# Start-up of a masked matmul chain: first column block masked without centring, another order of the first two blocks, third block in two halves of columns

### What is the reference?

```python
def _layernorm(x, eps=1e-5):
    m, v = mean(x, -1), var(x, -1)
    return (x - m) / sqrt(v + eps)

# x: (1, 16384, 4096) f32; layer A: 4096 x 4096 weight, masked in blocks of 32 x 32
block_mask = mask.reshape(128, 32, 128, 32).sum(axis=(1, 3)) > 0
w = weight * repeat(repeat(block_mask, 32, 0), 32, 1)
x = x + _layernorm(einsum('bsk,nk->bsn', _layernorm(x), w))

# layer B: base matmul, 28 experts of rank 8, the two best per token
h = _layernorm(x)
base, logits = h @ base_W.T, h @ gate_W.T
p = softmax(top2(logits))                      # the other 26 experts get 0
low = einsum('nd,erd->ner', h, lora_A) * (p * 2.0)
x = x + _layernorm(base + einsum('ner,eor->no', low, lora_B))
```

### What does the change do?

The first block is multiplied by its mask alone, in two halves of its rows (`first_masked`), and its column means come from 32 matmuls with ones over the masked block. The mean is taken off the results: VectorE adds column mean times row sum to each result of block 0 in PSUM (`c_cr`), and ScalarE evicts it after that. Token tile 1 is loaded behind mask pieces 4 to 7 and block 1; 202 matmuls on ones, whose result isn't used, run while those pieces land (`fill`). Block 1 runs behind one or two tiles of block 0. Block 2 is laid out, loaded and masked in two halves of 128 columns; eight token tiles pass over one half, then over the other. Its first half is loaded right behind token tile 15, ahead of mask pieces 10 and 11; block 3 is loaded in two halves between mask pieces.

```diff
+HW = NW // 2
+HALVED = 2
...
-FIRST = """k0 0.0 n0 1.0 n1 2.0 3.0 n2 0.1 4.0 n3 1.1 5.0 n4 2.1 6.0 n5 3.1 7.0 n6 4.1 8.0
-n7 5.1 9.0 n8 6.1 10.0 n9 7.1 11.0 n10 8.1 12.0 n11 9.1 13.0 n12 10.1 14.0 n13
-11.1 15.0 n14 12.1 n15 13.1 14.1 15.1 0.2 1.2 2.2 3.2 4.2 5.2 6.2 7.2 8.2 9.2
-10.2 11.2 12.2 13.2 14.2 15.2 0.3 1.3 2.3 3.3 4.3 5.3 6.3 7.3 8.3 9.3 10.3 11.3
-12.3 13.3 14.3 15.3""".split()
+FIRST = """k0 0.0 n0 w0 0.1 1.0 n1 2.0 n2 3.0 1.1 n3 4.0 2.1 n4 5.0 3.1 n5 6.0 4.1 n6 7.0 5.1
+n7 8.0 6.1 n8 9.0 7.1 n9 10.0 8.1 n10 11.0 9.1 n11 12.0 10.1 n12 13.0 11.1 n13
+14.0 12.1 n14 15.0 13.1 n15 14.1 15.1""".split()
...
@@ -126,11 +126,17 @@
     for word in FIRST:
         if word[0] == "k":
             yield "cw", JA[0], [0]
+        elif word[0] == "w":
+            yield "fill", None, [0]
         elif word[0] == "n":
             yield "mn", None, [int(word[1:])]
         else:
             t, c = word.split(".")
             yield "a", JA[int(c)], [int(t)]
+    yield "a", JA[2], G0
+    yield "a", JA[2], G1
+    for t in ALL:
+        yield "a", JA[3], [t]
...
                     self.unit_free.append([("ev", ev)])
-                    if job is JA[0]:
-                        self.unit_free[-1].append(("xs", t + 1))
...
-    wtn = np.stack([wp[j // 2][:, :, j % 2 * NW:(j % 2 + 1) * NW]
+    wtn = np.stack([wp[j // 2][:, :, j % 2 * NW:(j % 2 + 1) * NW].reshape(128, 32 * NW)
                     for j in range(1, NARROW)])
+    wtn[1] = wtn[1].reshape(128, 32, 2, HW).transpose(0, 2, 1, 3).reshape(128, 32 * NW)
...
-    wsum = reg[:, 0:1024].bitcast(F32)
-    whi = reg[:, 1024:1280]
-    wlo = reg[:, 1280:1536]
-    cwb = reg[:, 2048:2560].bitcast(F32)
+    cwb = misc[:, 8448:8960].bitcast(F32)
...
+    def masked_at(item, half=1):
+
+        if item == 0:
+            return 1 + half
+        if item == 1:
+            return 3
+        if item == HALVED:
+            return 4 + half
+        return item + 3
...
             def mask_of(q0, n):
                 for q in range(q0, q0 + n):
-                    if q in (8, 9):
-                        g.wait_ge(c_wm, 1)
                     if q >= 10:
...
+            def columns_half(c, h):
+
+                z = slice(4096 * h, 4096 * (h + 1))
+                g.dma_start(wslot(c)[:, z], wtn[c - 1][:, z]
+                            ).then_inc(s_n2b if c == HALVED and h else s_n[c], 16)
...
@@ -534,21 +555,27 @@
             first_half(0)
             first_half(1)
             token_rows(0)
-            token_rows(1)
             mask_of(4, 4)
             columns(1)
-            for t in range(2, NT - 2):
+            for t in range(1, NT - 3):
                 token_rows(t)
-            mask_of(8, 2)
+            mask_of(8, 1)
+            token_rows(NT - 3)
+            mask_of(9, 1)
             token_rows(NT - 2)
             token_rows(NT - 1)
+            columns_half(2, 0)
             mask_of(10, 2)
-            columns(2)
-            mask_of(12, 4)
-            columns(3)
-            mask_of(16, 8)
+            columns_half(2, 1)
+            mask_of(12, 2)
+            columns_half(3, 0)
+            mask_of(14, 2)
+            columns_half(3, 1)
+            mask_of(16, 2)
             a_piece(JA[4], 0)
+            mask_of(18, 2)
             a_piece(JA[4], 1)
+            mask_of(20, 4)
             mask_of(24, 8)
             a_piece(JA[5], 0)
             made = 32
...
                 if kind == "a":
-                    pe.wait_ge(c_wm, item + 1)
...
                 elif kind == "cw":
 
                     pe.wait_ge(c_on, 1)
-                    pe.wait_ge(c_ws, 1)
-                    wait_bank(pe, u)
-                    pe.matmul(bank(u)[:, 0:NW], ones[:], whi, start=True, stop=False)
-                    pe.matmul(bank(u)[:, 0:NW], ones[:], wlo, start=False, stop=True
-                              ).then_inc(c_cw, 1)
+                    w = wslot(0)
+                    for k in range(KC):
+                        if k % 16 == 0:
+                            pe.wait_ge(c_wm, masked_at(0, k // 16))
+                        ins = pe.matmul(bank(u)[:, 0:NW], ones[:],
+                                        w[:, k * C0W:k * C0W + NW],
+                                        start=(k == 0), stop=(k == KC - 1))
+                    ins.then_inc(c_cw, 1)
                     u += 1
+                elif kind == "fill":
+
+                    for q in range(4, 8):
+                        pe.wait_ge(s_me[q], 16)
+                        for _ in range(130 if q == 7 else 24):
+                            pe.matmul(bank(BANKS - 1)[:, 0:128], ones[:], ones[:],
+                                      start=True, stop=True)
+                elif kind == "a" and job is JA[HALVED]:
+
+                    w = wslot(HALVED)
+                    for h in range(2):
+                        pe.wait_ge(c_wm, masked_at(HALVED, h))
+                        for i, t in enumerate(tiles):
+                            if h == 0:
+                                token_ready(kind, t)
+                                wait_bank(pe, u + i)
+                            for k in range(KC):
+                                z = (h * KC + k) * HW
+                                ins = pe.matmul(bank(u + i)[:, h * HW:(h + 1) * HW],
+                                                lhsT(t, k), w[:, z:z + HW],
+                                                start=(k == 0), stop=(k == KC - 1))
+                            if h == 1:
+                                ins.then_inc(c_mm, 1)
+                    u += len(tiles)
...
-            mask_sums(4)
-            mask_sums(5)
-            after = {1: [6, 7], CNT.mm_of["a", 0, 14]: [8], CNT.mm_of["a", 0, 15]: [9],
-                     CNT.mm_of["a", NW, 13]: [10], CNT.mm_of["a", NW, 15]: [11]}
+            after = {1: [4, 5, 6, 7], CNT.mm_of["a", 0, 13]: [8],
+                     CNT.mm_of["a", 0, 14]: [9], CNT.mm_of["a", NW, 15]: [10, 11]}
...
-                        sc.wait_ge(c_mm, m)
+                        if job is JA[0]:
+                            sc.wait_ge(c_cr, t + 1)
+                        else:
+                            sc.wait_ge(c_mm, m)
...
                 if narrow(job):
-                    v.wait_ge(s_n[item], 16)
+                    v.wait_ge(s_n[item], 32 if item == 3 else 16)
...
-            def column_sums(h):
-
-                s3 = wsum.rearrange("p (a n) -> p a n", a=2, n=NW)
+            def first_masked(h):
+
                 v.wait_ge(s_n[0] if h else s_wa, 16)
-                for k in range(16 * h, 16 * h + 16, 2):
-                    w2 = first[:, k:k + 2, 0:NW]
-                    if k == 0:
-                        continue
-                    vw()
-                    vf(v.tensor_tensor(s3, first[:, 0:2, 0:NW] if k == 2 else s3,
-                                       w2, ALU.add))
+                vw()
+                for b in range(8):
+                    w3 = first[:, 16 * h:16 * (h + 1), b * 32:(b + 1) * 32]
+                    ins = v.tensor_scalar(w3, w3, bm[:, b:b + 1], None, ALU.mult)
+                ins.then_inc(c_wm, 1)
+
+            def halved_masked(h):
+
+                w3 = wslot(HALVED)[:, 4096 * h:4096 * (h + 1)].rearrange(
+                    "p (k n) -> p k n", k=KC, n=HW)
+                vw()
+                v.wait_ge(s_n2b if h else s_n[HALVED], 16)
+                for b in range(4):
+                    c = HALVED * 8 + 4 * h + b
+                    ins = v.tensor_scalar(w3[:, :, b * 32:(b + 1) * 32],
+                                          w3[:, :, b * 32:(b + 1) * 32],
+                                          bm[:, c:c + 1], None, ALU.mult)
+                ins.then_inc(c_wm, 1)
 
             def column_means():
 
-                vw()
-                s3 = wsum[:, 0:NW]
-                vf(v.tensor_tensor(s3, s3, wsum[:, NW:2 * NW], ALU.add))
-                vw()
-                s3 = s3.rearrange("p (b z) -> p b z", b=8, z=32)
-                vf(v.tensor_tensor(s3, s3, bm[:, 0:8].unsqueeze(2).to_broadcast(
-                    [128, 8, 32]), ALU.mult))
-                vw()
-                vf(v.tensor_copy(whi, wsum[:, 0:NW]))
-                vw()
-                v.tensor_tensor(wlo, wsum[:, 0:NW], whi, ALU.subtract
-                                ).then_inc(c_ws, 1)
                 v.wait_ge(c_cw, 1)
                 v.tensor_scalar(cwb, ps[CW_UNIT % BANKS][:, 0:NW], -1.0 / D, None,
                                 ALU.mult).then_inc(c_cv, 1)
                 v.wait_ge(c_cv, 1)
 
-            def first_columns():
-
-                for b in range(8):
-                    w3 = first[:, :, b * 32:(b + 1) * 32]
-                    ins = v.scalar_tensor_tensor(
-                        w3, w3, bm[:, b:b + 1],
-                        cwb[:, b * 32:(b + 1) * 32].unsqueeze(1).to_broadcast(
-                            [128, KC, 32]), ALU.mult, ALU.add)
-                ins.then_inc(c_wm, 1)
-
             def centred(t):
 
```

(44 more changed lines are left out.)

### What does the profiler show before the change?

The page is one execution under the profiler, slowest core; times in us unless marked ns, Lnnn a source line. Parts: engine busy times, 40 slices in busy tenths (PEclk is TensorE's granted clock), DMA queues, the critical chain, the costliest instruction groups (busy, mean ns, idle before and its releaser), DMA issues.

```text
span 2072.5 us, 28142 instructions; the slowest of 8 cores (2061.9 to 2072.5 us)
## 1 busy us (share of the span) xinstructions
PE 1934.9 (93%) x10562; PEld 1014.2 (49%) x10562; DVE 761.4 (37%) x1537; ACT 534.4 (26%) x1401; POOL 89.3 (4%) x170
## 2 busy tenths in 40 slices
PE   0796999999999699999999999999999999999896
PEld 0585885444444244444564444444456444444342
DVE  6574443323234228866067762000005132101055
ACT  0223223334323231322311223321111111111144
POOL 3100000000000000000000000000000000000000
PEclk9899999999999899999999999999999999999998
DMA  9998989998899867997659994455504988649785
GB/s 152 171 169 130 161 147 207 201 183 197 179 184 210 172 194 254 219 234 161 165 112 229 261 251 123 96 104 101 104 23 131 238 236 237 165 87 205 177 301 201
DMA packets 95606, 366.46 MB, mean 177 GB/s; under 512 B 10736, under 2 KB 45552, under 8 KB 77168
## 3 DMA queue, kind: packets, MB, share of 16 engines
q0 software_dynamic: 23904, 167.47, 48.1%
q1 hardware_dynamic: 32400, 165.72, 24.4%
q10 hardware_dynamic: 39168, 31.47, 4.9%
HBM read 450.30 MB, written 81.79 MB: 257 GB/s over the span
## 4 chain that ended last, share of the span: by engine, by line
PE 80%; DMA 13%; DVE 4%; issue 1%; another core or an unknown queue 1%; ACT 0%; POOL 0%; DVEq 0%; ACTq 0%; POOLq 0%; SPq 0%
PE ps L767 73%; DMA reg<-mk 5%; PE ps L744 3%; PE ps L779 3%; DMA ring<-wtw 2%; DMA ring<-bw 2%; DMA misc<-wt 1%; PE ps L731 1%; DMA x1s<-xT 1%; DMA ring<-wtn 1%; DVE ring L969 1%; DVE msum L944 1%; DVE xT L1107 1%; DVE misc L1011 0%
## 5 line engine op out<-in xcount | busy, mean ns | idle before, releaser
L767 PE MATMUL ps<-ring,xT 128*128 128x512 bf16 (+1 forms) x8064 | 1613.0, 360 | 48.6 <-DVE ring L969 40.9
L767 PEld LDWEIGHTS ps<-ring,xT 128*128 128x128 bf16 x8064 | 789.8, 98 | 840.0 <-issue 62.7
L886 ACT ACTIVATE evs<-ps 128x512 bf16<-128x512 f32 (+1 forms) x272 | 147.8, 543 | 1074.8 <-PE ps L779 599.5
L767 PE MATMUL ps<-misc,xT 128*128 128x257 bf16 (+1 forms) x1024 | 179.1, 336 | 23.8 <-DMA xT<-xp 13.2
L944 DVE TENSOR_REDUCE msum<-reg 128x2 f32<-128x2048 bf16 x52 | 118.8, 2285 | 162.7 <-DMA reg<-mk 162.7
L888 ACT ACTIVATE ps<-ps 128x512 f32<-128x512 f32 (+1 forms) x288 | 155.8, 541 | 0.0
L767 PEld LDWEIGHTS ps<-misc,xT 128*128 128x128 bf16 x1024 | 103.6, 101 | 95.8 <-issue 24.9
L969 DVE TENSOR_SCALAR ring<-ring,bm 128x512 bf16<-128x512 bf16 (+1 forms) x264 | 74.1, 359 | 190.5 <-DMA ring<-wtw 175.3
L1137 DVE COPY sst<-ps 128x28 f32<-128x28 f32 x16 | 3.0, 186 | 347.9 <-PE ps L744 347.8
L817 ACT ACTIVATE junk<-misc,sst 128x1024 bf16<-128x1024 f32 x64 | 73.5, 1148 | 212.6 <-DMA misc<-x 201.1
L1207 DVE TENSOR_SCALAR misc<-xT,sst 128x2048 f32<-128x2048 bf16 x16 | 20.5, 1284 | 267.4 <-DMA y<-misc 267.1
(11 more groups left out here) (107 smaller groups left out, 628.8 us busy)
## 6 DMA issues: line engine op xcount, KB each, us to landing
misc<-x SPq DMA_DIRECT2D x128, 512.0 KB, 9.6
ring<-bw POOLq DMA_DIRECT2D x29, 2048.0 KB, 16.0
ring<-wtw POOLq DMA_DIRECT2D x15, 2048.0 KB, 22.7
reg<-mk POOLq DMA_DIRECT2D x56, 512.0 KB, 9.7
y<-misc SPq DMA_DIRECT2D x24, 1024.0 KB, 11.7
xT<-xp POOLq DMA_DIRECT2D x32, 512.0 KB, 78.7
xT<-stga SPq DMA_DIRECT2D x16, 1024.0 KB, 12.0
x1s<-xT SPq DMA_DIRECT2D x16, 1024.0 KB, 17.3
```

What stands on the lines that cost most here:

```text
L767: ins = pe.matmul(b[:, 0:ow], lhsT(t, k), w[:, (k - k0) * sw:(k - k0) * sw + ow], start=(k == 0), stop=(k == KC - 1 and not low))
L886: sc.activation(out, p, AF.Copy, accum_out=acol[:, col:col + 1])
```

### How fast was the old version?

| what | value |
|---|---|
| median, lowest of the runs | 2077.69 us, 2075.15 us |
| span of the profiled execution, slowest core | 2072.5 us (cores: 2061.9 to 2072.5 us) |
| granted TensorE clock, mean of a core | 0.980 to 0.981 |
| TensorE (PE) busy | 1934.9 us, 93% |
| VectorE (DVE) busy | 761.4 us, 37% |
| ScalarE (ACT) busy | 534.4 us, 26% |
| chain that ended last | PE 80%, DMA 13%, DVE 4% |

### What was expected?

Loads were taken to bound the kernel up to 208 us, then TensorE without a gap to 528 us. 18 us gained less 4.7 us for the halves, net 13 us, gave 2077.7 - 13 = 2064.5 us; predicted 2064 us, 2056 to 2073.

### Faster or slower?

The edit hardly moved the run time (-0.41%).

| what | before | after |
|---|---|---|
| median, lowest of 21 runs each | 2079.38, 2073.94 us | 2070.60, 2067.22 us |
| span of the profiled execution | 2072.5 us | 2065.7 us |
| block 2 starts (mean of 8 cores) | 207.2 us | 191.4 us |
| first wide block starts | 321.1 us | 316.0 us |
| TensorE idle between the two | 0.0 us | 8.5 us |

The ratio is 0.9959, 95% interval 0.9951 to 0.9966: 0.41% faster, which is 8.5 us. In some executions the cores of one die run at a lower clock and the time is longer; the ratios here leave these out, the medians don't. The starts in the table are read from the timeline of TensorE on each core and averaged; the slowest core of the profile is core 4 after and core 5 before.

A forecast was written before the change was run, and what follows sets the result against it.

The forecast's parts named there:

- main cause: Up to block 2: earlier start of the blocks ahead and the 12.2 us gap removed, together 18 us gained.
- a remote risk: Evictions of half columns, 1.9 us apart, held by stores; part of the 2084 us case; over 2% slower given 0.01.
- price of the halves: Half-block matmuls: 1,024 of 128 columns against 512 of 256, 61.8 against 57.1 us, costing 4.7 us.
- The start at 38 us: First block starts when token tile 0 lands, near 39 instead of 52.25 us; mostly lost again, 3.5 us ahead by 86 us.
- VectorE's pass that takes the mean off the results: Added VectorE pass over a tile's results: claimed to stay hidden; no size given.
- The end of the first two blocks: Ahead of block 2: one column group fewer and less wait before the last mean; end near 190 instead of 195.8 us.
- The wait for tile 14: At 162 to 167 us: TensorE waits for this tile whatever the order, since the same bytes lie ahead.
- The gap ahead of block 2: Before block 2: first half loaded right after tile 15, masked before 190 us, taking away the 12.2 us gap.
- its case for a slower kernel: Half-column evictions held by stores, load stalls at 530 to 690 us unmoved: 2084 us; over 2% slower given 0.01.
- The late stall: Weight stream waits for TensorE again at 528 us, so the stall ending at 691.70 us moves with the 13 us gain.
- The rival: Load stalls at 530 to 690 us don't move; part of the 2084 us slower case, over 2% slower given 0.01.

The follow-up runs named there:

- run without waits: The changed kernel with the two loads of the first wide weight block put back behind mask pieces 16 to 23; ratio 0.9898 (0.9880 to 0.9915).

### Why was the forecast right, and where it was off?

The kernel was forecast 13 us faster and was 8.5 us faster (interval 7.1 to 10.2 us); 2064 us was forecast and 2070.60 us measured. The main cause of the gain is the one named, that TensorE reaches block 2 earlier: by 15.8 us, where the forecast had 18. What the forecast took for a remote risk, a wait for stores, then took back 8.5 us of it. The missed wait and a price of the halves that was too high have opposite signs, and together they brought the number closer than the reasoning was; that part is luck.

**Main cause.** Block 2 starts at 191.4 in place of 207.2 us (means of the eight cores): the first two blocks end 4.9 us sooner, and the gap behind them, 10.9 us, is closed. The larger part comes from the halves: half a block of 128 columns is masked with ScalarE's sums of mask pieces 8 and 9 only, a whole one needs those of 10 and 11 too. With block 2 whole again and the rest of the change in place it started at 201.2 us, behind ScalarE's sums of pieces 10 and 11. So 9.8 of the 15.8 us hang on the halves. Of the other 6.0 us, 4.4 came in the kernel before by moving the whole load of block 2 ahead of these pieces, and nothing else. 10.7 us of the 15.8 are lost before the wide blocks, which start at 316.0 in place of 321.1 us. From there all carries through: in the two kernels and the six varied ones the time from there to the restart near 680 us (where TensorE resumes behind the late stall, in which it waits for its weights) was 364.8 to 369.8 us, and from that restart to the end 1377.8 to 1380.1 us.

**The start at 38 us is worth nothing by itself.** The forecast said that the first block would start near 39 us and that this would mostly be lost in waits for token tiles. It started at 37.8 us. With this part alone in the kernel before, TensorE then waited 25.46 us for tile 2, and the kernel was slower, 1.0021 (1.0006 to 1.0035). The step failed in one point: VectorE's pass that takes the mean off the results was called hidden. Alone it isn't: in that trace ScalarE's eviction waits 12.86 us for VectorE, and a mask sum and with it the load of block 2 stand behind that eviction, so that block 2 started at 213.1 us, 5.9 us later. In the full change the sum of piece 8 stands one tile earlier, and block 2 starts early all the same.

**The end of the first two blocks: near.** 190 us was forecast, from 195.8 us; it was 192.2 us on the profiled core, and 191.4 against 196.3 us in the mean. The wait for tile 14 was to stay; it was 3.4 us in place of 4.7 us in the mean.

**The gap ahead of block 2: right in size, wrong in part of the reason.** It was to close because the half is loaded ahead of mask pieces 10 and 11. It closed. But with the half put behind those pieces (and the wide weight loads late) block 2 started at 190.9 against 189.8 us, less than two profiles of kernels that are the same up to there differ (1.6 us), and the time was the same, 0.9900 against 0.9898. The gap was then 3.1 us, mostly a wait for the half, and the blocks ahead ended 2.0 us sooner. So for the half its small need counts and not its place, while the whole load gained 4.4 us by its place, to 202.8 us.

**The price of the halves: over-sized.** 4.7 us forecast, from transposes at 60 ns. In a run without waits 1,024 matmuls of 128 columns took 57.2 us and 512 of 256 columns 56.1 us: 1.1 us, 56 ns a matmul. The Trainium skill, "TensorE: Matmul & The Clock Gate", section "Back-to-back issue gap", gives about 81 ns for 128 columns in a stream with weight loads; this case's trace shows 56 ns in such a stream, and the measurement decides.

**The missed term: TensorE waits for stores, 8.5 us.** The forecast put a hold-up of the half columns' evictions by stores only into its case for a slower kernel, and the sum had nothing for it. It came. Two things are needed for it:

- the stores are slow at that time, because two wide weight loads, 4 MB together, are issued at 225 and 240 us, ahead of mask pieces that in the kernel before kept them until 266 us. A 64 KB store issued between 225 and 255 us takes 25.3 to 27.6 us (medians of the eight cores), against 5.9 to 6.5 us before. With the two loads put back it takes 4.7 to 5.9 us, TensorE idles 0.1 us, and the kernel is at 0.9898 (0.9880 to 0.9915) of the one before. The slow stores aren't gone there. They come later, behind the wide loads: of those issued between 262 and 285 us a store takes 22.1 to 29.0 us, in the kernel before 25.7 to 28.7 us and in the change 3.5 to 6.3 us. Neither in that run nor in the kernel before does TensorE wait for them;
- and results pile up against four store buffers. Eight tiles' results, withheld while the first half runs, come 1.8 us apart instead of 3.5 us. With eight buffers instead of four and the loads still early, the stores stay slow (median 25.0 to 27.6 us of those issued from 200 to 275 us), TensorE idles 1.1 us and the kernel is at 0.9916 (0.9884 to 0.9948). With block 2 whole and the loads early the stores are slow as well, TensorE doesn't wait, and the time is that of the change, 0.9958 (0.9944 to 0.9972): what the halves win at the start, 9.8 us, they lose again to these waits.

The stores have a queue of their own (ScalarE's) and the loads another (GpSimd's), and still one slows the other. The Trainium skill, "DMA: Bandwidth & Descriptors", section "Queues, rings and completion order", says that each DMA engine takes packets from its queues in turn; the store times of 6 and 27 us here agree with queues that share the engines. What it is in the wide loads that slows a store more than mask pieces do, their size or their packets, no run here separates.

**The sum.** 15.8 us won by the start of block 2, less 1.1 for the halves, 8.5 of waits and 1.1 of the remainder, leaves 5.1 us at the wide blocks. The remainder fits the clock, as a difference of two losses. After, TensorE is slow again behind its wait: on core 0, behind 5.42 us of idle, 32 matmuls took 5.78 us in place of 3.65, and from the start of block 2 to the wide blocks the change takes 2.8 us more than its waits and the 113.3 us of the run without waits. Before, the gap ahead of block 2 had the same cost: the granted clock was 0.80 from 200 to 225 us, and blocks 2 and 3 took 113.9 us in place of 112.2 (twice 56.1), 1.7 us. The forecast priced neither. The spans of the profiled executions show 6.8 us (5.1 at the wide blocks, the rest between there and the end) and the 21 runs 8.5 us; where the last 2 us arise, one profile of each kernel doesn't settle.

Without the waits for stores (wide loads put back) the wide blocks start 18.0 us earlier than before and the time is 1.0% less, some 21 us (17.7 to 25.0): more than the 13 forecast. Closing the gap also gave back the slow clock, and this made up for the price of the halves.

**The late stall moves with TensorE: right.** The forecast had the stall near 690 us move with the earlier start. The rival, that loads fix the restart near 690 us, was excluded by three runs in which it came at 670 to 672 us, 17 to 19 us earlier than before, with wide blocks that had started 15.6 to 18.0 us earlier.

### What carries over to other kernels?

Loads issued earlier than their consumer needs are not free: here 4 MB of weights, first used at 303 to 316 us and issued from 225 us on, made the 64 KB stores behind them take 25 to 28 us in place of 6, while a burst of results needed them, and cost 0.6%. The same loads issued at 257 us slowed the stores as much, but at a time when TensorE could bear it. When results are withheld and then come at twice the pace, count the store buffers against the time that a store takes under load, not in quiet. And when a start-up step is made shorter, ask what the next one waits for: half a weight block that needs half of the mask sums brought the start of that block 9.8 us forward, and a first block that starts 14 us earlier brought nothing by itself. The 9.8 us reached the time only once the stores behind it kept up.

### What was not expected of the hardware?

- A 64 KB store (128 partitions of 512 bytes) takes 5 to 6 us beside mask pieces of 512 KB and 22 to 29 us behind two weight loads of 2 MB, wherever in time these stand, though the DMA share is high in both (0.93 and 1.03 on core 2 of the run with the wide loads put back).
- Matmuls of 128 columns with a new weight load each run at 56 ns, 57.2 us for 1,024, though each weight load is shown with about 98 ns.
